# A transformer block on one core: position and type rows by an adding gather, and the query, key and value products in two banks

### Which function is being tuned?

```python
h = layernorm(word_emb[ids] + type_emb[types] + pos_emb[pos]) * gamma + beta      # eps 1e-12

x = layernorm(h)                                                                  # eps 1e-5
q, k, v = split(x @ in_proj_weight.T + in_proj_bias)
a = softmax((q / |q|) @ (k / |k|).T * exp(min(logit_scale, log 100)))             # 12 heads
h = h + (a @ v * head_scale) @ out_w.T + out_b

# 3 causal experts with one gate (top 2 of 3), then the output projection
h = h + mixed_expert_attention(layernorm(h)) @ Wp + bp
```

### What does the change do?

The position and type tables are added on VectorE to a table of 256 rows (type * 128 + position), which is stored in device memory. The rows of tiles 1 to 15 are fetched from it by a second indirect DMA for each tile, which adds them to the word rows in place; tile 0 has its rows gathered singly and added on VectorE. The one-hot matrices, their matmuls and the adds go. The 576 columns of the input product are split into two halves of 288, each in a bank of its own; the 128 first rows of the contraction are one matmul for each half, and the remaining 64 rows (63 of the input and the bias) are one matmul for each half on 64 rows of the array, with the input repeated on the upper 64 rows. The last input column is replaced by ones: the last row of the weights is subtracted from the others, using that a normalised row sums to zero. The values are copied by ScalarE straight into the layout of the weighted sum (six buffers), without GpSimd's copy. The projection has its result in a free part of the score bank. The order within a stage changes on all engines.

```diff
@@ gpsimd
+            def gather(t):
+                rows_of(word[:, t, :], word_emb, ids_w, t, s_word[t])
+            def gather_pt(t):
+                if t == 1:
+                    pool.wait_ge(s_cix, 1)
+                    pool.wait_ge(s_ptd, 16)
+                pool.wait_ge(s_word[t], 16)
+                pool.indirect_dma_start(word[:, t, :], None, pos_type_d,
+                                        bass.IndirectOffsetOnAxis(ids_c[:, t:t + 1].bitcast(U32), 0),
+                                        compute_op=ALU.add).then_inc(s_pt[t], 16)
+            gather(0)
+            pool.wait_ge(s_idx, 32)
+            rows_of(pos_0[:], pos_emb, ids_p, 0, s_pt[0])
+            rows_of(type_0[:], type_emb, ids_t, 0, s_pt[0])
+            gather(1)
...
-            for t in range(2, 8):
-                gather(t)
-            LATER_WORDS = ((8,), (9, 10), (), (11, 12), (13,), (14,), (15,), ())
+            gather(2)
...
@@ gpsimd stages: squares(s-2), rstd2(s-1), rnorm(s-2), rstd1(s), unit_lo(s-3), then
-                if on(3):
-                    augment_v(s - 3, 1 - b)
...
-                if isinstance(s, int) and s < LO:
-                    if s == 0:
-                        mask_rows(0)
-                        causal_mask()
-                    if s == 1:
-                        mask_rows(1)
-                    for t in LATER_WORDS[s]:
-                        gather(t)
+                if s == 0:
+                    gather_pt(1)
+                    gather(3)
+                    gather_pt(2)
+                    gather(4)
+                if 0 < s and s + 4 < T:
+                    gather(s + 4)
+                if 0 < s and s + 2 < T:
+                    gather_pt(s + 2)
+                if 2 <= s < 4:
+                    mask_rows(s - 2)
+                if s == T + 1:
+                    causal_mask()
@@ scalar
-                act.activation(xt[b][:].rearrange("p a n -> p (a n)"), psA[:, 2 * P:4 * P], ACT.Copy).then_inc(s_xc, 1)
+                act.activation(xt[b][:], psAC[:, :, QV:QV + P], ACT.Copy).then_inc(s_xc, 1)
...
+            def copy_v(t, i):
+                wait(act, s_pv, 3 * (t - NV + 1))
+                v = vaug[i][:].rearrange("p (a h) x -> p a h x", a=2)[:, :, :, 0:D]
+                act.activation(v, psAC[:, :, C:QV].rearrange("p a (h d) -> p a h d", d=D), ACT.Copy).then_inc(s_v, 1)
@@ vector
+            def centre_w():
+                dve.wait_ge(s_win, 16 * 6)
+                dve.tensor_tensor(wi_f[:], wi_f[:], wl_f[:], ALU.subtract).then_inc(s_wc, 1)
+                for p in range(2):
+                    rows = slice(p * CB, (p + 1) * CB - 1)
+                    dve.tensor_tensor(wi_r[rows, :], wi_r[rows, :], wl_f[rows, p, :], ALU.subtract).then_inc(s_wc, 1)
...
@@ vector stages
-                if on(0):
-                    build_onehot(s, b)
-                    embed(s, b)
+                if s == 0:
+                    first_rows()
+                if on(1):
+                    normalise2(s - 1, 1 - b)
                 if on(3):
                     units(s - 3, 1 - b)
-                if on(6):
-                    residual(s - 6, b)
                 if on(2):
                     square_sums(s - 2, b)
                 if on(4):
                     maxima(s - 4, b, 0)
                 if on(0):
-                    embed_rows(s, b)
-                if on(1):
-                    normalise2(s - 1, 1 - b)
+                    embed_stats(s, b)
                 if on(4):
                     maxima(s - 4, b, 1)
                 if on(0):
-                    embed_stats(s, b)
+                    centre(s, b)
+                    normalise(s, b)
+                    stats2(s, b)
                 if on(4):
                     maxima(s - 4, b, 2)
-                if on(0):
-                    centre(s, b)
-                    normalise(s, b)
                 if on(5):
                     attn_out(s - 5, 1 - b)
-                if on(0):
-                    stats2(s, b)
+                if on(6):
+                    residual(s - 6, b)
@@ tensor
+            def qkv_wide(t, b):
+                wait(pe, s_xc, t + 1)
+                wait(pe, s_v, t)
+                if t == 0:
+                    pe.wait_ge(s_wc, 3)
+                for p in range(2):
+                    pe.matmul(psAC[:, p, 0:QV], xt[b][:, 0, :], wi_f[:, p, :], start=True, stop=False, skip_group_check=True)
+
+            def qkv_narrow(t, b):
+                for p in range(2):
+                    r = slice(64 * p, 64 * p + 64)
+                    m = pe.matmul(psAC[:, p, 0:QV], xt[b][r, 1, :], wi_r[r, :], start=False, stop=True, skip_group_check=True)
                 m.then_inc(s_qkv, 1)
@@ tensor stages
...
                 if on(4):
                     scores(s - 4, b, 0)
+                if on(1):
+                    x_transpose(s - 1, 1 - b)
+                if on(4):
                     transposes(s - 4, b, 1)
-                if on(0):
-                    pos_rows(s, b)
...
                     scores(s - 4, b, 1)
                     transposes(s - 4, b, 2)
...
+                if on(1):
+                    qkv_wide(s - 1, 1 - b)
+                if on(4):
+                    scores(s - 4, b, 2)
                 if on(5):
                     weighted(s - 5, 1 - b, 2)
+                if on(1):
+                    qkv_narrow(s - 1, 1 - b)
...
                 if on(5):
                     back_transpose(s - 5, 1 - b)
+                if on(6):
+                    project(s - 6, b)
```

More of the change, by code:

```diff
@@ L59, in block_kernel @@
     HG = H // NG
+    QV = NQKV // 2
+    NV = 6
     ctx = ExitStack()
@@ L98, in block_kernel @@
         qk_scale = sb("qk_scale", [P, 2 * H])
[L99 removed]
+        wi_f = sb("wi_f", [P, 2, QV])
+        wi_r = sb("wi_r", [P, QV])
+        wl_f = sb("wl_f", [P, 2, QV])
         w2_f = sb("w2_f", [P, 2, NW2])
@@ L149, in block_kernel @@
         nmt = two("nmt", [P, P], F16)
-        vnew = two("vnew", [P, C])
-        vaug = two("vaug", [P, H, SLOT])
+        vaug = [sb(f"vaug{i}", [P, H, SLOT]) for i in range(NV)]
         et = two("et", [P, J, 2, P])
@@ L187, in block_kernel @@
         s_w2l = sem("w2_low")
-        s_word = [sem(f"word_rows_{i}") for i in range(LO + 1)]
-        s_oh = sem("onehot_built")
-        s_pos = sem("pos_rows_out")
+        s_idx = sem("other_ids_loaded")
+        s_cix = sem("table_index")
+        s_ptd = sem("position_type_table_stored")
+        s_row0 = sem("first_tile_rows")
+        s_word = [sem(f"word_rows_{i}") for i in range(T)]
+        s_pt = [sem(f"position_type_rows_{i}") for i in range(T)]
         s_e1 = sem("embed_dve")
@@ L244, in block_kernel @@
         k_bd = sb("k_bd", [P, U, 3, 2 * P])
-        q0_raw = [pos_row_i[0:HD, 2 * P * i:2 * P * (i + 1)].bitcast(F32) for i in range(2)]
+        q0_raw = two("q0_raw", [HD, 2 * P])
         v_all = word[:].rearrange("p t c -> p (t c)").rearrange("p (k d) -> p k d", d=HD)
@@ L275, in block_kernel @@
         p_yt = two("p_yt", [P, 2, 2 * P])
-        p_o = [x[:].rearrange("p (a n) -> p a n", a=2) for x in qkf]
+        p_o = [x[:].rearrange("p (a n) -> p a n", a=2) for x in sq]
         q_st = sem("p_stats")
@@ L412, in gather, with rows_of @@
[L412 to L417, removed]
-                gather(t)
+            def rows_of(dst, table, ids, t, done):
+                pool.indirect_dma_start(dst, None, table, bass.IndirectOffsetOnAxis(ids[:, t:t + 1].bitcast(U32), 0)).then_inc(done, 16)
+            def gather(t):
+                rows_of(word[:, t, :], word_emb, ids_w, t, s_word[t])
@@ L506, in stages @@
                     rnorm(s - 2, b)
-                if on(3):
-                    augment_v(s - 3, 1 - b)
                 if on(0):
-                    wait(pool, s_e1, 4 * s + 4)
+                    wait(pool, s_e1, 2 * s + 2)
                     rstd(ve1[b], rs1[b], mv1[b], eps[:, 2:3], s_ln1, s)
@@ L781, in _, with tables @@
             for b in range(2):
[L782 to L784 removed]
+                dve.memset(xn[b][:, C - 1:C], 1.0)
+                dve.memset(xn[b][:, 2 * P - 1:2 * P], 1.0)
+                dve.memset(oa[b][:, C:C + 1], 1.0)
+                dve.memset(oa[b][:, C + 1:2 * P], 0.0)
                 dve.memset(p_xn[b][:, :, C:C + 1], 1.0)
                 dve.memset(p_xn[b][:, :, C + 1:2 * P], 0.0)
[L787 to L789 removed]
+                dve.memset(p_yt[b][HD:HD + 1, 1, :], 1.0).then_inc(s_one, 1)
+            for i in range(NV):
+                dve.memset(vaug[i][:, :, D:DA], 1.0)
+                dve.memset(vaug[i][:, :, DA:SLOT], 0.0).then_inc(s_one, 1)
+            def tables():
+                dve.wait_ge(s_idx, 32)
+                dve.scalar_tensor_tensor(ids_c[:], ids_t[:], float(P), ids_p[:], ALU.mult, ALU.add).then_inc(s_cix, 1)
+                dve.wait_ge(s_tabs, 32)
+                dve.tensor_tensor(pos_type[:], type_tab[:], pos_tab[:].unsqueeze(1).broadcast_to([P, 2, C]), ALU.add).then_inc(s_tb, 1)
```

(86 more changed lines are left out.)

123 lines of the change are left out of this document (46 added, 77 removed).

### Where does the old version spend its time?

The page is one execution under the profiler, slowest core; times in us unless marked ns, Lnnn a source line. Parts: engine busy times, 40 slices in busy tenths (PEclk is TensorE's granted clock), DMA queues, the critical chain, the costliest instruction groups (busy, mean ns, idle before and its releaser), DMA issues.

```text
span 281.5 us, 7145 instructions
## 1 busy us (share of the span) xinstructions
PE 241.2 (86%) x2471; PEld 177.2 (63%) x2471; DVE 188.6 (67%) x538; ACT 164.8 (59%) x461; POOL 132.3 (47%) x332
## 2 busy tenths in 40 slices
PE   4448685999899999999999888799898877999985
PEld 4335464655556656566656555557788866888874
DVE  7653667688888888888875744125657537678772
ACT  1001233577887777787777765303988883665650
POOL 5777687688766678666675435012232210000000
PEclk9857977999999999999999999999999999799999
DMA  6931000000100000000000000000000000001011
GB/s 214 243 71 31 0 12 18 14 17 15 30 16 17 5 13 14 16 16 16 15 5 14 16 16 17 16 14 0 2 1 2 0 1 2 0 30 56 30 58 56
DMA packets 8763, 8.00 MB, mean 28 GB/s; under 512 B 2707, under 2 KB 8151, under 8 KB 8600
## 3 DMA queue, kind: packets, MB, share of 16 engines
q1 hardware_dynamic: 7240, 5.66, 7.0%
q0 software_dynamic: 768, 1.57, 2.1%
q10 hardware_dynamic: 720, 0.31, 0.5%
HBM read 4.40 MB, written 1.57 MB: 21 GB/s over the span
## 4 chain that ended last, share of the span: by engine, by line
PE 40%; POOL 19%; DVE 19%; issue 10%; ACT 7%; DMA 3%; ACTq 1%; POOLq 0%; DVEq 0%
PE psC L1131 4%; PE psA L1235 4%; PE psT L1369 4%; POOL rs L457 3%; DMA lscale<-in_logit_scale 3%; PE psB L1176 3%; DVE h L870 2%; PE psT L1316 2%; DVE ssq L888 2%; PE psD L1226 2%; PE psS L1339 2%; PE psT L1202 2%; DVE oa L911 2%; PE psT L1360 2%; PE psS L1185 2%
## 5 line engine op out<-in xcount | busy, mean ns | idle before, releaser
L903 DVE TENSOR_REDUCE nmx<-psS 128x4 f16<-128x512 f32 x48 | 33.1, 689 | 12.1 <-PE psS L1185 10.4
L617 ACT ACTIVATE et<-psT 128x512 f32<-128x512 f32 x48 | 28.6, 597 | 6.3 <-PE psT L1203 6.1
L607 ACT ACTIVATE qkt<-psB 128x512 f16<-128x512 f16 x48 | 28.3, 590 | 5.5 <-PE psB L1176 5.4
L1161 PE MATMUL psC<-wi_f,xt 128*128 128x384 f32 x64 | 26.9, 546 | 0.0
L457 POOL TENSOR_TENSOR rs<-ve,minus_half 128x1 f32<-128x1 f32 x32 | 19.9, 622 | 2.5
L1213 PE MATMUL psD<-et,vaug 128*32 128x128 f32 x384 | 20.4, 285 | 0.3 <-ACT et L617 0.3
L1131 PE MATMUL psT<-keep_in,ident_h 128*128 128x128 f16 x172 | 16.7, 278 | 3.6 <-DVE ident_b L774 3.6
L1185 PE MATMUL psS<-qkt 64*128 64x128 f16 x192 | 13.8, 223 | 6.6 <-ACT qkt L607 5.2
L1176 PE MATMUL psB<-ident_h,qks 128*128 128x128 f16 x192 | 19.1, 222 | 0.0
L413 POOL DMA_INDIRECT word<-in_word_emb,ids_w x16 | 16.4, 1028 | 5.3 <-issue 3.8
L1202 PE MATMUL psT<-nmt,mm_lhs 64*128 64x128 f16 x192 | 16.8, 221 | 1.7 <-ACT et L617 1.7
(11 more groups left out here) (222 smaller groups left out, 692.9 us busy)
## 6 DMA issues: line engine op xcount, KB each, us to landing
hb<-h1t SPq DMA_DIRECT2D x16, 96.0 KB
out<-qkf SPq DMA_DIRECT2D x8, 192.0 KB, 2.0
pos_row_i<-in_pos_ids SPq DMA_DIRECT2D x1, 1024.0 KB
wi_f<-in_w_in SPq DMA_DIRECT2D x1, 288.0 KB
word<-in_word_emb,ids_w POOLq DMA_INDIRECT x16, 3.2
type_tab<-in_type_emb SPq DMA_DIRECT2D x1, 192.0 KB
w_f<-in_w_qk SPq DMA_DIRECT2D x1, 192.0 KB
wi_f<-in_w_in SPq DMA_DIRECT2D x1, 144.0 KB
```

The lines of the kernel that those rows point to most:

```text
L607: act.activation(qkt[b][:, g, :, :].rearrange("p a n -> p (a n)"), trb, ACT.Copy).then_inc(s_qkt, 1)
L617: act.activation(et[b][:, 2 * g:2 * g + 2, :, :].rearrange("q j p c -> q p j c"), psT[:, :, 0:2 * P].rearrange("q p (j c) -> q p j c", j=2 ...
L903: dve.tensor_reduce(dst, psS[:, :, 0:2 * P].rearrange("q p (j c) -> q p j c", j=2), AX.X, ALU.max, negate=True).then_inc(s_mx, 1)
L1161: m = pe.matmul(psC[:, 0:2 * C], xt[b][:, c, :], wi_f[:, c, 0:2 * C], start=(c == 0), stop=(c == 1))
```

### How long did it take before?

| | |
|---|---|
| median of 3 runs | 282.59 us |
| the profiled execution's own time | 283.24 us |
| its span in the trace | 281.5 us |
| mean granted TensorE clock | 0.957 of full speed |
| busy: TensorE matmul, weight load | 241.2 us (86%), 177.2 us (63%) |
| busy: VectorE, ScalarE, GpSimd | 188.6 us (67%), 164.8 us (59%), 132.3 us (47%) |
| chain that ended last | TensorE 40%, GpSimd 19%, VectorE 19%, issue 10%, ScalarE 7%, DMA 3% |
| DMA in all | 8.00 MB, mean 28 GB/s |

### What was predicted before the run?

The prediction took a ring through in-order engines as the bound, 10.2 us a stage without gathers and 12.8 with two against 8.34. Stage losses less the start's gain made about +43 us: 323 us, 8 in 10 between 300 and 342.

### Did it help?

The kernel now needs 28.3% more time.

The changed kernel takes 362.43 us (median of 4 runs, 361.12 to 363.95) against 282.57 us for the kernel before on the same chip: 1.283 times the time (95% interval 1.276 to 1.290), 80 us more. The profiled execution has a span of 361.8 us and a mean granted TensorE clock of 0.83 of full speed, against 281.5 us and 0.957.

What follows compares the result with a forecast made beforehand.

Steps and rivals of the forecast that it cites:

- a ring through in-order engines: Steady attention stage: a closed loop of waits through several engines, none full; 8.34 us before the change.
- the relief of VectorE and TensorE: One-hot, three matmuls and two adds leave each stage; both engines get lighter, but neither sets the end afterwards.
- GpSimd's second gather: A second gather per tile on GpSimd, gathers now in stages 1 to 13; about 2.6 us in stages with two.
- VectorE's new first place: VectorE starts its stage with the second normalisation, so GpSimd waits about 2.2 us after rs before Newton.
- the product ahead of the last weighted sum: On TensorE the first products precede the last weighted sum, delaying the copies behind it by about 1 to 2 us.
- the sum of the ring: Steady stage: 2.2 + 5.2 + 2.8 = 10.2 us without gathers, 12.8 us with two, against 8.34 us.
- One term: From the seed's end to GpSimd's low halves: 3.7 us before, 5.2 us in the sum with the later copies.
- The wait of VectorE and ScalarE before Newton: After GpSimd's rs: xn 0.5, unit 0.55, sums 0.7 and ScalarE's seed 0.31, about 2.2 us.
- the stretch from the low halves to the next `rs`: On GpSimd, from the low halves (L494) to the end of the next rs: 2.8 us, gathers not counted.
- the weighing by stages: Losses: stages 5 to 11 25 us in all, 12 to 17 some 10, 2 to 4 some 8.
- The start: Before the steady stages, the start of the kernel was to gain 1 or 2 us.
- The way to the other side: Gathers' issue hides in GpSimd's idle time, VectorE, relieved about 1 us a stage, leads: 268 us; faster 0.08.

Runs made afterwards that it cites:

- a third one on VectorE: On VectorE, units and square sums before the second normalisation; never run alone, with the two other order moves on the changed kernel 320.47 us.

### Why was the prediction wrong?

**What held.** The prediction was that no engine is full in a stage, that the stage is a ring through in-order engines, that the relief of VectorE and TensorE doesn't count, and that GpSimd's second gather, VectorE's new first place for the second normalisation and the product ahead of the last weighted sum lengthen the ring. The runs bear this out, but for VectorE's new first place, which was changed only together with the other two moves. The main cause of the 80 us is this: the steady stage went from 8.3 to 15.3 us as one closed loop. In it GpSimd works 5.9 us, 3.1 us of them for two gathers that lie in the loop with nothing beside them; then it gives the second norm's `rs` and gets the high halves, without which it can't go on, only 9.4 us later, over VectorE's normalisation, TensorE's transposes, input product and last weighted sum, and ScalarE's copies. TensorE ran that stretch at half clock.

Three edits show the loop. Moving one GpSimd operation, the low fp16 halves of the unit vectors, behind the gathers, with all work kept, took the kernel from 362.4 to 333.7 us. Moving the last weighted sum ahead of the input product on TensorE, again with all work kept, gave 334.0 us. Leaving out the adding gathers gave 331.9 us. With both moves and a third one on VectorE the full work took 320.5 us, and without the adding gathers 301.1 us. So order and adding gathers together hold 61 of the 80 us; for the 19 us that are left no run shows the cause.

**What was mis-sized.** The forecast was 323 us, between 300 and 342, and 362 came. The step that failed is the sum of the ring: 10.2 us without gathers and 12.8 us with two. The loop measures 15.3 us with two. The sum had TensorE's part at nothing but a delay of 1 to 2 us, on the ground that TensorE gets lighter and doesn't set the end; TensorE's matmuls do lie in the loop, and they ran at half clock.

- One term runs from the end of ScalarE's seed, the first guess for GpSimd's Newton steps of the inverse roots, to the start of the low halves. The sum had 5.2 us for it, 3.7 from the old stage and 1.5 for the product ahead of the weighted sum. It is 7.3 us (131.83 to 139.13), which is 2.1 of the 2.5 us by which the loop was missed. Where the clock was full the same stretch took 5.4 us: in a late stage of the changed kernel itself, and in a stage of the kernel with filler matmuls, where it had been restored. The input product alone is 1.24 us there and 2.29 us at half clock. So 1.9 us of this term are the clock, which the sum had at nothing.
- Two gathers were put at 2.6 us by the plain gather's 1.03 us. They take 3.13 us, because an adding one takes 1.6 us.
- The wait of VectorE and ScalarE before Newton was put at 2.2 us and is 2.1 us; the stretch from the low halves to the next `rs` was put at 2.8 us, and is 2.7 us without the gathers. Both terms held.

That 5.2 us comes so near the 5.4 us of full clock is in part luck. The 3.7 us in it are GpSimd's own work in the old stage, Newton steps above all, and in the new stage this work is not in the loop: it ends 3.9 us before the high halves come, and still 1.9 us before them at full clock. The path behind `rs`, the second norm's inverse root, was wrong there, and its length nearly right.

The second part of the miss is in the weighing by stages. The sum's own 12.8 us, less 8.34, make 31 us over the seven stages 5 to 11 and not the 25 us that were put down. Measured are 42 us (55.6 less 13.7). Stages 12 to 15 lost another 21 us where 10 were forecast for 12 to 17, and stages 1 to 4 lost 12 us (13.7 less 1.5) where 8 were forecast for 2 to 4.

**The clock.** In the old kernel TensorE was busy for 99 of the 105 us from 75 to 180 us, and its granted clock was 1.00. In the changed one it was busy for 73 of them and idled 3.5 us in one piece before the input transpose of a stage; its granted clock was 0.71 on average, a mix of its two levels of 1.2 and 2.4 GHz. The Trainium skill, in "TensorE: Matmul & The Clock Gate", section "Part 1: The HAM clock gate", says that a monitor halves the array's clock when the engine has been little busy. These two traces agree with it.

The clock is a consequence of the longer loop that then makes it longer still, and it is the smaller part: 1.9 of the 6.9 us by which the steady stage grew. With filler matmuls one stage had the full clock and took 13.35 us, where the changed kernel took 15.3. The sum of the ring, 12.8 us, was right to 0.6 us for that stage. Over the stages of tiles 6 to 15 the clock makes some 17 us of the 80; this is an estimate from single stages of the two kernels, seven times 1.9, twice 1.3 and once 1.2 us. The kernel with filler as a whole was only 4 us faster, since most of its stages didn't get the full clock. The moves in the order, which gave 28 and 29 us, brought the clock from 0.71 to 0.81 as well; but a stage with the weighted sum moved ahead took 12.2 us at a granted clock of 0.50, 3 us less than a stage of the changed kernel, so the order counts without the clock.

**The start.** A gain of 1 to 2 us was forecast, and 1.5 us were lost up to the first tile. VectorE now waits until 12.56 us for the broadcast last row of the input weights and then spends 1.6 us on centring them, ahead of the first tile's rows.

**The way to the other side**, that the gathers would hide in idle time and the kernel take 268 us, did not come about. Hidden they could be, as moving the low halves behind them shows (29 us less), but then a path over GpSimd's Newton steps, VectorE and TensorE remained that kept even the kernel with three moves and without adding gathers at 301 us.

### What carries over to other kernels?

Before moving work to an engine that is idle a quarter of the time, follow the loop that passes through it: a wait that another in-order engine ends only after an answer from this engine can't be filled by work placed elsewhere in the order, so that all added work adds to the stage. Where work must be added, put it in front of the operation that waits longest (here one moved line was worth 29 us of 80). And when a ring gets longer, price TensorE's pieces in it once more at the lower clock, as a TensorE that waits longer inside such a loop may be granted less of it (here 0.71 on average, and 1.9 us more a stage).

### What did the runs show of the hardware?

- An indirect DMA that adds takes GpSimd 1.61 us to issue (15 of them), a plain one of the same 128 rows of 192 floats 1.07 us (16 of them), both with some 0.3 us before each.
- A TensorE that had less to do and waited longer was busy for longer: with 2,453 matmuls against 2,471 its busy time went from 241.2 to 263.4 us, at a mean granted clock of 0.83 against 0.957.
- Input products in two banks with the 64 remaining rows on two halves of the array do cost TensorE less at full clock: the wide and the narrow part are 1.24 and 0.76 us, where the products before were 1.56 and 0.82 us. At half clock, in most stages of the changed kernel, they are 2.29 and 1.33 us.
